# Causal attention loop: every group of heads in two slices of queries, one weighing per step

## The diff under test

All four groups take the form of the last one: 15 steps over the first two query tiles, then 16 over the third, 31 steps per group and 124 in all. Each step has one pair of score matmuls on opposite halves of the array, one exponential, and one weighing of the step two before. The unsliced steps are gone, and so is the order in which two weighings stood in every other step of group 3. Ahead of the loop only the maxima of group 0's first slice (32) and 6 more are taken, where it was 48 and 6; the other 154 are spread over the steps by a rate, against dates set four steps ahead of need. Maxima are joined and queries turned once per slice, eight times instead of five. The warming transposes around the start of the loop are fewer ahead of it (3 to 2, 10 to 4) and new in its first two steps (3 each).

```diff
-WHOLE = [(n, kt, 0, QW) for n in range(LAST_GROUP) for kt in range(KEY_TILES)]
-CUT = P * (OWN - 1)
-FIRST_SLICE = [(LAST_GROUP, kt, 0, CUT) for kt in range(OWN0 + OWN - 1)]
-SLICED = FIRST_SLICE + [(LAST_GROUP, kt, CUT, QW) for kt in range(KEY_TILES)]
-KEY_STEPS = WHOLE + SLICED
...
+FIRST_ROWS = OWN - 1
+CUT = P * FIRST_ROWS
+SLICES = ((0, FIRST_ROWS), (FIRST_ROWS, OWN))
...
+MAX_OF = OWN * HG * (NT // 4)
+MAX_ENDS = [MAX_OF * n + HG * (NT // 4) * last for n in range(NG) for first, last in SLICES]
+FIRST_MAX = MAX_ENDS[0]
+QUERY_ROWS = [(n, *rows) for n in range(NG) for rows in SLICES]
+GROUP = [(kt, 0, CUT) for kt in range(OWN0 + FIRST_ROWS)] + [(kt, CUT, QW) for kt in range(KEY_TILES)]
+STEPS = [(n, *step) for n in range(NG) for step in GROUP]
+SECOND = OWN0 + FIRST_ROWS
...
-WEIGHED_AT = {0: (2,), 1: (2,)} | {i: (3, 2) for i in range(3, len(SLICED), 2)}
-WEIGHED_AT[len(SLICED) - 1] = (2, 1)
-SLICE_JOBS = {3: ("acc", LAST_GROUP - 1), LAST_MAX_SLICE + 3: ("q", NG)}
+TURN_BEHIND = (0, 2, 4, 5, 6)
 EARLY = PROLOGUE_BANKS
+LEAD = 4
+JOBS = {4: "acc", SECOND - 3: "second", len(GROUP) - 3: "first"}
+JOB_CLEAR = 2
+JOB_UNITS = {"q": 4, "acc": 3}
+WEIGHED_AT = {i: (2,) for i in range(len(GROUP))}
...
 def lay_out():
...
+    until = [0.0]
+    for n, kt, left, right in STEPS:
+        until.append(until[-1] + (1.0 if left else 1.7))
+    due = []
+    for m in range(1, len(MAX_ENDS)):
+        n, second = divmod(m, 2)
+        due.append((MAX_ENDS[m], until[len(GROUP) * n + (SECOND if second else 0) - LEAD]))
+    maxima, exact, done = [], float(FIRST_MAX + EARLY), FIRST_MAX + EARLY
+    for i in range(len(STEPS)):
+        rate = max([(end - exact) / max(1.0, by - until[i]) for end, by in due if end > exact], default=0)
+        exact = min(exact + rate * (until[i + 1] - until[i]), float(MAX_ENDS[-1]))
+        new = min(math.ceil(exact - 0.01), MAX_ENDS[-1])
+        maxima.append(range(done, new))
         done = new
...
-            for unit in range(MAX_BASE[1], MAX_BASE[1] + EARLY):
-                keep_warm(nc, K, ps[:, MISC, 0:P], 3)
+            for unit in range(FIRST_MAX, FIRST_MAX + EARLY):
+                keep_warm(nc, K, ps[:, ACC, 0:P], 2)
                 max_unit(unit)
-            turn_queries(0)
-            keep_warm(nc, K, ps[:, ACC, 0:P], 10)
...
-            for d in range(PAIRS):
...
-                score_pair(n, 2 * at, 0, lots[0].stop)
...
-                if d:
-                    weigh(2 * d - 2)
...
-                score_pair(n, 2 * at, 1, lots[2].stop)
...
-                score_pair(n, 2 * at + 1, 0, lots[3].stop)
...
-                    weigh(2 * d - 1)
-                score_pair(n, 2 * at + 1, 1, lots[4].stop)
...
-            for i in range(len(SLICED)):
-                job = SLICE_JOBS.get(i)
+                if unit == FIRST_MAX + EARLY // 2:
+                    turn_queries(0)
+            keep_warm(nc, K, ps[:, ACC, 0:P], 4)
+
+            for i in range(len(STEPS)):
+                job = job_at(i)
                 if job and job[0] == "q":
                     turn_queries(job[1])
                 elif job:
                     turn_acc(job[1])
-                score_slice(i, SLICE_MAX_AT[i].start)
-                for unit in SLICE_MAX_AT[i]:
+                score(i, MAX_AT[i].start)
+                for unit in MAX_AT[i]:
                     max_unit(unit)
-                for before in WEIGHED_AT.get(i, ()):
-                    weigh(len(WHOLE) + i - before)
-            weigh(len(KEY_STEPS) - 1)
+                if i < 2:
+                    keep_warm(nc, K, ps[:, ACC, 0:P], 3)
+                for ago in WEIGHED_AT.get(i % len(GROUP), ()):
+                    if i >= ago:
+                        weigh(i - ago)
+            weigh(len(STEPS) - 2)
+            weigh(len(STEPS) - 1)
```

More of the change, by code:

```diff
@@ L10 @@
+import math
 from contextlib import ExitStack
@@ L1636 @@
 HEADS_BY_SIDE = (0, 2, 1, 3)
-PARTS_OF = [(j, h, part) for part in GO for j in range(OWN) for h in HEADS_BY_SIDE]
-MAX_BASE = [len(PARTS_OF) * n for n in range(NG + 1)]
-LAST_GROUP = NG - 1
-WHOLE = [(n, kt, 0, QW) for n in range(LAST_GROUP) for kt in range(KEY_TILES)]
-CUT = P * (OWN - 1)
-FIRST_SLICE = [(LAST_GROUP, kt, 0, CUT) for kt in range(OWN0 + OWN - 1)]
-SLICED = FIRST_SLICE + [(LAST_GROUP, kt, CUT, QW) for kt in range(KEY_TILES)]
-KEY_STEPS = WHOLE + SLICED
[L1645 to L1650, removed]
+FIRST_ROWS = OWN - 1
+CUT = P * FIRST_ROWS
+SLICES = ((0, FIRST_ROWS), (FIRST_ROWS, OWN))
+MAX_UNITS = [(0, j, h, part) for rows in SLICES for part in GO for j in range(*rows) for h in HEADS_BY_SIDE]
+MAX_UNITS += [(n, j, h, part) for n in range(1, NG) for j in range(OWN) for part in range(NT // 4)
+              for h in HEADS_BY_SIDE]
+MAX_OF = OWN * HG * (NT // 4)
[5 more added lines that the diff above has]
+SECOND = OWN0 + FIRST_ROWS
 def first_query(kt):
@@ L1672 @@
-SLICE_JOBS = {3: ("acc", LAST_GROUP - 1), LAST_MAX_SLICE + 3: ("q", NG)}
-def lay_out():
-    maxima, jobs = [], []
-    done = MAX_BASE[1] + EARLY
-    for d in range(PAIRS):
[L1680 to L1688, removed]
+LEAD = 4
@@ new lines, with job_at @@
+JOBS = {4: "acc", SECOND - 3: "second", len(GROUP) - 3: "first"}
+JOB_CLEAR = 2
+JOB_UNITS = {"q": 4, "acc": 3}
+WEIGHED_AT = {i: (2,) for i in range(len(GROUP))}
+def job_at(step):
+    n, at = divmod(step, len(GROUP))
+    kind = JOBS.get(at)
+    if kind == "acc" and n:
+        return ("acc", n - 1)
+    if kind == "second":
+        return ("q", 2 * n + 1)
+    if kind == "first" and n + 1 < NG:
+        return ("q", 2 * n + 2)
+    return None
+def lay_out():
+    until = [0.0]
[10 more added lines that the diff above has]
+        new = min(math.ceil(exact - 0.01), MAX_ENDS[-1])
@@ L1689, in lay_out @@
         maxima.append(range(done, new))
-        jobs.append(job)
         done = new
-    slices = []
-    for i in range(len(SLICED)):
[L1694 to L1705, removed]
@@ L1708 @@
-JOB_GAP = {"q": 0, "acc": 4}
-JOB_CLEAR = 3
-JOB_UNITS = {"q": 6, "acc": 4}
+    assert done == MAX_ENDS[-1]
+    return maxima
 def share_banks():
     bank, before = {}, {}
-    for unit in range(MAX_BASE[1] + EARLY):
-        bank[unit] = unit % PROLOGUE_BANKS
+    for unit in range(FIRST_MAX + EARLY):
+        bank[unit] = (unit - FIRST_MAX) % PROLOGUE_BANKS
         before[unit] = ("max", unit - PROLOGUE_BANKS) if unit >= PROLOGUE_BANKS else None
@@ L1722, in share_banks @@
     order, shy = [4, 5, MISC], JOB_UNITS["acc"]
[L1723 to L1732, removed]
+    first_behind = [MAX_AT[i].start for i in range(len(STEPS)) if job_at(i)]
+    for i in range(len(STEPS)):
+        if job_at(i):
+            before_job[job_at(i)] = held[MISC]
+            held[MISC] = job_at(i)
+            shy = JOB_UNITS[job_at(i)[0]]
+        for unit in MAX_AT[i]:
             shy -= 1
@@ L1746 @@
 MISC = 7
-MAX_AT, JOB_AT, SLICE_MAX_AT = lay_out()
+MAX_AT = lay_out()
 MAX_BANK, MAX_BEFORE, JOB_BEFORE = share_banks()
-SCORES_BY = [2 * (step + 1) for step in range(len(WHOLE))] + [2 * len(WHOLE) + i + 1 for i in range(len(SLICED))]
+LAST_MAX_STEP = max(i for i in range(len(STEPS)) if len(MAX_AT[i]))
 def share_scores():
     room, before, held = [], [], {}
[L1755 to L1758, removed]
+    for step in range(len(STEPS)):
+        rooms = 3 if step > LAST_MAX_STEP else 2
+        room.append(min(range(rooms), key=lambda b: held.get(b, -1)))
         before.append(held.get(room[-1]))
-        held[room[-1]] = unit
+        held[room[-1]] = step
     return room, before
@@ L1949, in take_out @@
             def take_out(n):
-                dve.wait_ge(S["c_pv"], GROUP_STEPS[n])
+                dve.wait_ge(S["c_pv"], len(GROUP) * (n + 1))
                 past(dve, S["c_acc_tp"], n)
@@ L1978, in unit_max @@
                 dve.wait_ge(S["c_mx"], unit + 1)
-                past(dve, S["c_mfin"], n - 1)
+                past(dve, S["c_mfin"], 2 * (n - 1))
                 nc.vector.tensor_reduce(mparts[:, n % 2, HG * j + h, part:part + 1],
@@ L2009, in _ @@
             add_parts(3)
-            for unit in range(MAX_BASE[1]):
+            for unit in range(FIRST_MAX):
                 unit_max(unit)
@@ L2013, in _ @@
                     low_parts(LOW_AFTER[unit])
-            for unit in range(MAX_BASE[1], MAX_BASE[1] + EARLY):
+            for unit in range(FIRST_MAX, FIRST_MAX + EARLY):
                 unit_max(unit)
[L2016 to L2026, removed]
-                for unit in SLICE_MAX_AT[i]:
+            for i in range(len(STEPS)):
+                for unit in MAX_AT[i]:
                     unit_max(unit)
[L2029 to L2032, removed]
+                if i > 1 and i % len(GROUP) == 1:
+                    take_out(i // len(GROUP) - 1)
+                if job_at(i) and job_at(i)[0] == "acc":
+                    finish_out(job_at(i)[1])
             take_out(NG - 1)
@@ L2092, in _, with out_q, exps @@
                 out_turned(t)
-            def out_q(m, some):
```

(105 more changed lines are left out.)

## The computation

```python
x = x + 0.5 * _L0_ffn_ref(_layernorm(x), ...)
x = x + _L0_attn_ref(_layernorm(x), W_attn, b_attn, W_proj, b_proj)
x = x + 0.5 * _L0_ffn_ref(_layernorm(x), ...)

def _L0_attn_ref(x, W_attn, b_attn, W_proj, b_proj):     # T 2048, C 128, H 16, D 8
    q, k, v = jnp.split(x @ W_attn + b_attn, 3, axis=-1)
    q, k, v = (split_heads(q), split_heads(k), split_heads(v))
    q = apply_p_rope(q, positions, D)
    k = apply_p_rope(k, positions, D)
    attn = jnp.einsum('bhqd,bhkd->bhqk', q, k) / jnp.sqrt(D)
    attn = jnp.where(causal_mask, attn, jnp.finfo(attn.dtype).min)
    attn = jax.nn.softmax(attn, axis=-1)
    y = jnp.einsum('bhqk,bhkd->bhqd', attn, v)
    return y.transpose(0, 2, 1, 3).reshape(B, T, C) @ W_proj + b_proj
```

## Where the time went without the edit

| | us |
|---|---|
| median of 3 runs | 695.01 |
| profiled execution, its own time | 695.97 |
| its span on the slowest core (core 5) | 694.2 |
| TensorE matmuls busy | 649.8 (94%) |
| VectorE busy | 494.4 (71%) |
| ScalarE busy | 469.9 (68%) |
| spans of the eight cores | 680.5 to 694.2 |
| mean granted TensorE clock of the cores | 0.961 (core 5) to 0.998 |

### Profiler output for the unedited kernel

The page is one execution under the profiler, slowest core; times in us unless marked ns, Lnnn a source line. Parts: engine busy times, 40 slices in busy tenths (PEclk is TensorE's granted clock), DMA queues, the critical chain, the costliest instruction groups (busy, mean ns, idle before and its releaser), DMA issues. The chain is left out here.

```text
span 694.2 us, 16395 instructions; the slowest of 8 cores (680.5 to 694.2 us)
## 1 busy us (share of the span) xinstructions
PE 649.8 (94%) x6113; PEld 442.1 (64%) x6113; DVE 494.4 (71%) x1122; ACT 469.9 (68%) x1265; POOL 219.9 (32%) x162
## 2 busy tenths in 40 slices
PE   3898999989999989999999999999999998998997
PEld 1335888876653368888766886545554556685675
DVE  2897688865648967887758689878877624843843
ACT  1878888977348889997844365455678894754652
POOL 0698266410528904442213462000000001610600
PEclk9999999999999999999999999979999999888887
DMA  5802333225010023332300410000000000231210
GB/s 118 234 0 62 93 91 89 85 78 186 1 31 0 1 81 96 90 90 79 96 3 1 109 51 1 1 1 1 1 1 1 2 2 1 62 95 30 64 33 11
DMA packets 27310, 36.02 MB, mean 52 GB/s; under 512 B 8456, under 2 KB 15712, under 8 KB 26592
## 3 DMA queue, kind: packets, MB, share of 16 engines
q1 hardware_dynamic: 27232, 34.98, 17.9%
HBM read 14.84 MB, written 0.20 MB: 22 GB/s over the span
## 5 line engine op out<-in xcount | busy, mean ns | idle before, releaser
L1980 DVE TENSOR_REDUCE c_mparts<-c_ps 128x1 f32<-128x512 f32 (+2 forms) x192 | 114.1, 651 | 29.4 <-PE c_ps L2241 18.1
L1148 ACT ACTIVATE sS<-ps,mx 128x128 f32<-128x128 f32 x304 | 106.9, 380 | 20.2 <-DVE mx L788 20.0
L601 POOL TENSOR_TENSOR ta<-qk,rc 128x1024 f32<-128x1024 f32 x32 | 75.6, 2362 | 107.9 <-DVE tb L435 91.3
L2112 ACT ACTIVATE c_ks<-c_ps 128x768 f32<-128x768 f32 (+2 forms) x96 | 70.0, 769 | 33.7 <-PE c_ps L2262 24.6
L788 DVE TENSOR_REDUCE mx<-ps 128x4 f32<-128x512 f32 x76 | 49.1, 686 | 46.2 <-PE ps L1352 46.2
L1277 PE MATMUL ps<-room,sS 128*128 128x512 f32 x128 | 62.8, 614 | 4.3 <-DMA qks<-in_k_scale 3.3
L1148 ACT ACTIVATION_READ_ACCUMULATOR sS<-ps,mx 128x1 f32 x304 | 66.6, 219 | 0.0
L2241 PE MATMUL c_ps<-c_kT,c_qmT 64*128 64x512 f32 (+2 forms) x192 | 56.4, 458 | 3.0 <-DVE c_mparts L1980 1.0
L2306 PE MATMUL c_ps<-c_ks,c_vv 128*32 128x384 f32 (+2 forms) x632 | 54.0, 432 | 0.4 <-ACT c_ks L2112 0.3
L539 POOL MEMSET v<- 128x512 f32 x2 | 1.2, 598 | 160.5 <-DVE y_tok L119 160.3
L464 ACT COPY pt<-ps 128x512 f32<-128x512 f32 x70 | 45.1, 645 | 9.9 <-PE ps L1371 8.0
(11 more groups left out here) (212 smaller groups left out, 1552.7 us busy)
## 6 DMA issues: line engine op xcount, KB each, us to landing
vs<-v SPq DMA_DIRECT2D x38, 256.0 KB, 2.3
ve<-v SPq DMA_DIRECT2D x76, 128.0 KB, 2.4
rc<-in_rope_cc SPq DMA_DIRECT2D x2, 1024.0 KB, 11.0
rs<-in_rope_s SPq DMA_DIRECT2D x2, 1024.0 KB, 13.7
room<-in_wqkv SPq DMA_DIRECT2D x2, 768.0 KB, 6.1
wqkv<-in_wqkv SPq DMA_DIRECT2D x2, 768.0 KB, 5.8
w<-in_w SPq DMA_DIRECT2D x4, 341.0 KB
x_tok<-in_x SPq DMA_DIRECT2D x4, 256.0 KB, 8.6
```

Source lines behind the costliest of these rows:

```text
L601: nc.gpsimd.tensor_tensor(by_head(ta[:, i % 2]), by_head(qk[:, i]), rc[:, i].rearrange("p z a d -> p z (a d)").rearrange("p z (o d) -> p z ...
L1148: nc.scalar.activation(prob[:, slot(i), s, :], ps[:, score_bank(i, z), j * P:(j + 1) * P], ACT.Exp, bias=mx[:, p, s:s + 1], accum_out=rsum ...
L1980: nc.vector.tensor_reduce(mparts[:, n % 2, HG * j + h, part:part + 1], ps[:, MAX_BANK[unit], 0:width], AX_X, ALU.max).then_inc(S["c_max"], 1)
L2112: nc.scalar.activation(pr[:, step % 4, 2 * pair:2 * pair + 2, off:], ps[:, room:room + 2, off:QW], ACT.Exp, scale=float(D2) ** -0.5).then_ ...
```

## A guess before measuring

It took VectorE as the bound ahead of the loop, and TensorE and ScalarE waiting for each other and for VectorE in it. Sum: 695 - 6 - 8 = 681 us, 8 in 10 between 667 and 695.

## On the chip

New time over old: 1.0357, so slower.

The changed kernel took 716.82 us (median of 4 runs, 714.25 to 721.71) beside 694.23 us for the kernel before on the same chip: ratio 1.0357, 95% interval 1.0315 to 1.0400. 681 us had been forecast, so both the size and the sign were wrong.

A forecast was written before the change was run, and what follows sets the result against it.

The forecast's parts named there:

- the price of a sliced group: In the loop: 25 us for the sliced group plus 6 us for 23 more maxima, about 31 us against 35 unsliced.
- 8 us gained: In the loop: three groups at 4 us less each make 12 us, taken as 8 because of some waits.
- The late steps run at ScalarE's pace and stay so: In the loop: steps without maxima run at ScalarE's pace, 11 exponentials in 5 us, and this does not change.
- The stretch ahead of the loop: Ahead of the loop: removing 16 maxima at 0.556 us frees 8.9 us of VectorE, counted as 6 us because key transposes stay.
- The strongest way to a slower kernel: In the loop: 360 more short TensorE instructions at 0.05 us add 18 us, giving 699 us; slower had chance 0.14.

## Looking back

### Why the prediction was wrong

**The main cause.** The loop of the causal stage grew from 125.7 to 148.2 us, by as much as the whole kernel (694.23 to 716.82 us). The largest part that one edit gives back comes from one weighing per step; the rest is the 16 maxima moved into the loop (1.3 to 7.2 us) and up to 8.4 us that came with slicing the first three groups. TensorE goes from the score matmuls (64 rows by 128 columns of the array) to the weighing (128 by 32) and back in 122 places instead of 63. In the last group's late steps, whose work did not change, such a turn costs 0.33 us: 0.67 us per step with a weighing of its own, 1.01 us for two steps that share one place. 59 more turns are 59 x 0.33 = 19 us of TensorE's time, an estimate. The page "TensorEngine Tiling (Array Packing)" of the Trainium skill, in Key Properties, says that changing the tiling mode, not just the tile, drains TensorE. The trace agrees, as the two forms are different modes; whether it is the mode or the change of number format that costs here was not separated.

Part of those 19 us went into waits that the old loop had: 15.4 us for exponentials and 12.0 us for maxima in 90 us, where 4.8 and 2.8 us are left. With the weighings put back in pairs, and nothing else, the loop took 141.3 us. With the 16 moved maxima also taken ahead of the loop again it took 134.1 us, where single weighings took 146.9 us with the maxima in that place. So the order costs 6.9 to 12.8 us of the 22.5, by what else TensorE has to do, and about 9 to at most 16 with the lower clock in two of these loops taken out. The same order alone in the old kernel's one sliced group cost 4.3 us in that group, with no instruction added.

**The step that failed** was the price of a sliced group. The prediction took the columns of scores, exponentials and weighings as equal in both forms, set 35 us for each unsliced group (an average of 42.5, 34.4 and 28.4 on its core, the first with a stretch at clock 0.50) against 25 us for the sliced one, and added 6 us for 23 more maxima: 31 us a group, and with 8 us gained about 118 us of loop. The first three groups take 37.7, 40.1 and 39.8 us. Three things in that price were wrong.

- The count of maxima. The old sliced group carried 10, not some 16, and the new layout gives the groups 48, 48, 45 and 13, not 38 or 39 each. The first three carry 35 to 38 more than the group that was priced, not 23. At the prediction's own 0.25 us the four groups come to 34.0, 34.0, 33.3 and 25.3 us, 126.5 in all, where the old loop took 126.0 by the same measure: the forecast gain was gone before anything ran.
- The size of a maximum. The old unsliced groups took 38.7, 34.4 and 28.4 us with 54, 44 and 30 maxima, 0.43 us for each. So the 35 against 25 us had compared many maxima with few, and not one form with the other. With the weighings in pairs, the form that had been priced, the sliced groups took 36.3, 37.8, 38.5 and 26.3 us, 138.9 in all; over 24.5 us that is 0.31 to 0.40 us per added maximum in the first three, joins and query turns included.
- The order of weighings. The price came from a sliced group that weighed twice in every other step. The change drops exactly that, the diff said so, and the sum gave it no term. It takes the loop from 138.9 to 148.5 us. The last group, which carries 13 maxima instead of 10, takes 30.9 us instead of 24.5.

Taken in this order, of the 30.5 us between 118 and 148.5 this puts 8.5 to the count, 12.4 to the size and 9.6 to the order. "The late steps run at ScalarE's pace and stay so" fell too: 0.67 us against about 0.5, and the engine that sets the pace is TensorE.

**The stretch ahead of the loop**: 6 us were to come from 16 maxima fewer, at VectorE's pace of 0.556 us. At most 1.2 came: 35.4 us before, 34.2 after on cores at full clock. With all 54 maxima put back there, and the rest as changed, the stretch took 33.8 us, so not even that came from the maxima; the warming transposes, fewer in both, may account for it. VectorE did get freer, from 10.00 to 7.67 us busy in 10, but that was not what the loop waited for. ScalarE's 16 copies of transposed keys run from 407.5 to 437.3 us on one core before and from 410.2 to 440.0 us on one after, 29.8 us each, while the maxima run beside them. That these transposes and copies set the length was not tried. So the move of the maxima gave nothing ahead and lengthened the loop, by 1.3 us with single weighings and 7.2 us (141.3 - 134.1) with pairs. One engine busy in every microsecond of a stretch was read as its bound, without following the last thing the next stage waits for.

**The strongest way to a slower kernel** was given as 360 more short TensorE instructions at 0.05 us, 18 us back and 699 us in all. It had the right engine and side but the wrong unit, and was given too small a chance. With the weighings in pairs all 360 are still issued and 6.9 us are gone; in the old sliced group 4.3 us are added by order alone. So the turn costs where the number of instructions stays the same; what the 360 instructions cost by themselves, within the 8.4 us left over with both parts undone, was not tried. Its 699 us was too low also because it took the 6 us ahead of the loop and the 8 in it as earned.

**What is left.** With pairs and with the maxima ahead, the loop is still 8.4 us longer than before (134.1 against 125.7), and the kernel's ratio is 1.0112. Its third group took 34.8 us with 40 maxima, where the old second one took 34.4 us with 44. That remainder comes with slicing the first three groups: smaller pieces, 360 more short TensorE instructions, three more joins and query turns, other instants at which results are taken out, and a stretch at clock 0.66. In the changed kernel single steps behind a group's start take 2.1 to 3.5 us instead of 1.25, and in one TensorE waited 1.71 us for VectorE, which did a join and an output chain back to back. Which of these makes up the 8.4 us was not tried.

### What to carry to other kernels

Before a stretch is priced from another, count what each of them carries: groups with 54, 44 and 30 maxima in one trace gave the price of a maximum that an average hid. Count how often TensorE turns between different shapes of work, as well as its columns and instructions: read the period of a steady stretch in both orders from one trace and charge every new turn. Then ask who sets the pace: in the late steps, where TensorE did, every turn was paid; where it waited for others, putting the old weighings together made the kernel 1.4% slower. Before work is moved out of a stretch, follow the last event that the next stretch waits for, because a full engine there may only run beside it.

### What the runs showed of the hardware

- A turn of TensorE from 64 x 128 score matmuls to 128 x 32 weighings and back cost 0.33 us beside the work: 1.01 us per two steps with a shared place in the kernel before, 0.67 us per step with one weighing in the changed kernel and in the old one with single weighings in its sliced group.
- A second maxima matmul on the other half of the array was nearly free: one took 0.50 us, two on opposite halves 0.50 us together; steps over 256 queries with one or with two maxima repeated every 1.23 to 1.28 us, and laying them in twos left the loop at 146.9 to 148.4 us. The page "TensorE: Matmul & The Clock Gate" of the Trainium skill, in "Part 3: Packing small matmuls — row/col tiling", describes how matmuls on different row groups of the array overlap; the trace agrees.
- The granted clock dipped inside the loop on some cores of most kernels, at differing places: 0.66 from 480 to 490 us on a core of the kernel with both parts undone (TensorE busy 8.65 of the 10 us), and 0.71, 0.84 and 0.77 in the three slices from 520 to 535 us with the pairs alone, behind a slice in which TensorE was busy 4.42 of 5 us. A loop time is compared best between cores that show 1.00 throughout.
